# Attention over compressed blocks: softmax narrowed to the blocks a tile can see, and two engines' programs written out

### What is the reference?

```python
b, t, _ = h.shape                                  # 2, 1024; H = 16 heads, D = 128, M = 16
nb = t // M                                        # 64 compressed blocks
ck = rmsnorm(h.reshape(b, nb, M * HID) @ W_comp, k_norm_w)
blk_end = jnp.arange(nb) * M + (M - 1)
valid = blk_end[None, :] < pos[:, None]
c_scores = jnp.einsum('bhtd,bnd->bhtn', q, ck) * scale
c_out = attend(c_scores, valid[None, None], sink, ck, 'bhtn,bnd->bhtd')
...
sw_out = attend(sw_scores, sw_mask[None, None], sink, v_sw, 'bhts,bsd->bhtd')
ao = (c_out + sw_out).transpose(0, 2, 1, 3).reshape(b, t, G, H // G * D)
...
x = x + ga * attention
x = x + gb * ffn(layernorm(x) * (1 + cb) + sb)
```

### What was edited?

The softmax over blocks (mask-add, maximum, subtraction, exponential, sum, product with the reciprocal) runs over the sink and the blocks that the tile can see: 1 + 8, 1 + 16, up to 1 + 64 columns a head. The sink moves from column 64 to column 0, so that what is seen is one stretch. The first tile of a batch sees 8 blocks, in the scores too, where it had 64. The columns of the probabilities that stay unwritten are zeroed at the start of each batch, in both slots. The programs of ScalarE and GpSimd are written out for each body, since the widths differ from body to body; the loop is gone from the helper that lays out the steps, and with it the parts of the index arithmetic that served it.

```diff
@@ class At
-            self.live = not isinstance(m, int) or 0 <= m * UNROLL + self.c < GROUPS
-            self.starts_batch = isinstance(m, int) and m in FIRST_OF_BATCH and 0 <= self.c < GPT
-            self.blocks = NB
-            if isinstance(m, int) and not self.starts_batch:
-                self.blocks = PER * ((m * UNROLL + self.c) // GPT % TPB + 1)
+            self.live = 0 <= m * UNROLL + self.c < GROUPS
+            self.starts_batch = m in FIRST_OF_BATCH and 0 <= self.c < GPT
+            self.blocks = PER * ((m * UNROLL + self.c) // GPT % TPB + 1)
+            self.seen = slice(0, 1 + self.blocks)
@@ steps
-        ends = list(alone[1:]) + [BODIES]
-        for m, end in zip(alone, ends):
-            body(m)
-            if end > m + 1:
-                with engine.Fori(m + 1, end) as later:
-                    body(later)
+        for m in range(BODIES):
+            for r in range(UNROLL):
+                step(m, r)
@@ ScalarE
-            act.activation(cs[:, g.slot], cs[:, g.slot], ACT.Exp).then_inc(s["c_exp"], 1)
+            act.activation(cs[:, g.slot, :, g.seen], cs[:, g.slot, :, g.seen], ACT.Exp).then_inc(s["c_exp"], 1)
@@ VectorE
-            first = SLIDE if g.starts_batch else NB - g.blocks
+            first = NB - g.blocks
             mask = kons[:, K_CMASK:K_PERSIST].rearrange("p (u n) -> p u n", u=HG)[:, :, first:first + g.blocks]
-            dve.scalar_tensor_tensor(logits[:, g.j, :, 0:g.blocks], S_COMP[:, :, 0:g.blocks], LENGTH * SCALE, mask,
+            dve.scalar_tensor_tensor(logits[:, g.j, :, 1:1 + g.blocks], S_COMP[:, :, 0:g.blocks], LENGTH * SCALE, mask,
                                      ALU.mult, ALU.add).then_inc(s["c_log"], 1)
...
-            dve.tensor_reduce(cmx[:, g.slot], logits[:, g.j], AX.X, ALU.max).then_inc(s["c_max"], 1)
+            dve.tensor_reduce(cmx[:, g.slot], logits[:, g.j, :, g.seen], AX.X, ALU.max).then_inc(s["c_max"], 1)
...
-            dve.tensor_reduce(csm[:, g.slot], cs[:, g.slot], AX.X, ALU.add).then_inc(s["c_sum"], 1)
+            dve.tensor_reduce(csm[:, g.slot], cs[:, g.slot, :, g.seen], AX.X, ALU.add).then_inc(s["c_sum"], 1)
...
-        for sums, sinks, at in ((logits, sinkb, NB), (prob, sink_e, P)):
+        for sums, sinks, at in ((logits, sinkb, 0), (prob, sink_e, P)):
@@ GpSimd
-            pool.tensor_tensor(cs[:, g.slot], logits[:, g.j], cmx[:, g.slot].unsqueeze(2).broadcast_to([P, HG, NB + 1]),
+            pool.tensor_tensor(cs[:, g.slot, :, g.seen], logits[:, g.j, :, g.seen],
+                               cmx[:, g.slot].unsqueeze(2).broadcast_to([P, HG, 1 + g.blocks]),
                                ALU.subtract).then_inc(s["c_sub"], 1)
...
-            pool.tensor_tensor(pc[:, g.slot].rearrange("p (h n) -> p h n", h=HG), cs[:, g.slot, :, 0:NB],
-                               crs[:, g.slot].unsqueeze(2).broadcast_to([P, HG, NB]), ALU.mult
+            if g.starts_batch and g.j < 2:
+                pool.memset(pc[:, g.slot], 0.0).then_inc(s["c_zero"], 1)
+                wait(pool, "c_zero", g.j + 1 + 2 * FIRST_OF_BATCH.index(g.m))
+            pool.tensor_tensor(pc[:, g.slot].rearrange("p (h n) -> p h n", h=HG)[:, :, 0:g.blocks],
+                               cs[:, g.slot, :, 1:1 + g.blocks],
+                               crs[:, g.slot].unsqueeze(2).broadcast_to([P, HG, g.blocks]), ALU.mult
                                ).then_inc(s["c_nrm"], 1)
```

More of the change, by code:

```diff
@@ L974, in attention_programs @@
              "sc_mm merged tanhed exped w_masked w_sum w_rec p_nrm p_nrm3 pT_mm p_hi p_lo pm_hi pm_lo "
-             "c_log c_max c_sub c_exp c_sum c_rec c_nrm cT_mm cT_hi cT_lo "
+             "c_zero c_log c_max c_sub c_exp c_sum c_rec c_nrm cT_mm cT_hi cT_lo "
              "cv_mm ao_hi ao_lo wp_mm y_st x_done").split()
@@ L987, in attention_programs @@
     FIRST_OF_BATCH = (0, BODIES // BATCH)
-    EVERY = tuple(range(BODIES))
     PER = NB // TPB
@@ L1020, in loaded, with steps @@
             return (self.m + self.c // UNROLL) * per + per
-    def steps(engine, *operations, alone=(0,), after=None):
+    def steps(*operations, after=None):
         def step(m, r):
@@ L1029, in step @@
                     operation(g)
-        def body(m):
+        for m in range(BODIES):
             for r in range(UNROLL):
                 step(m, r)
-        ends = list(alone[1:]) + [BODIES]
-        for m, end in zip(alone, ends):
-            body(m)
-            if end > m + 1:
-                with engine.Fori(m + 1, end) as later:
-                    body(later)
         for r in range(DEPTH):
@@ L1192, in first_products @@
                         pe.matmul(bank[w][:], w_hi[:, PLACE[0], cols], norm["hT"][0][:, x, k], start=(k == 0 and x == 0), stop=False)
-        steps(pe, (0, query), (3, transpose_probs), (2, scores), (3, transpose_compressed), (4, project_first),
-              (1, transpose_query), (3, window_values), (4, project_second), (3, other_values), alone=EVERY,
+        steps((0, query), (3, transpose_probs), (2, scores), (3, transpose_compressed), (4, project_first),
+              (1, transpose_query), (3, window_values), (4, project_second), (3, other_values),
               after={2: first_transposes, 4: first_products})
@@ L1263, in weight_squares @@
         def weight_squares(g):
-            if g.c == 0 and since(g.m):
+            if g.c == 0 and g.m:
                 wait(act, "w_squared", CUTS * g.m)
@@ L1274, in weight_squares @@
                 act.activation(piece, piece.bitcast(I32), ACT.Square, bias=minus_zero[:, 0:1],
-                               accum_out=squares_w[:, bass.ds(g.m * CUTS + n, 1)]).then_inc(s["w_squared"], 1)
+                               accum_out=squares_w[:, g.m * CUTS + n:g.m * CUTS + n + 1]).then_inc(s["w_squared"], 1)
         def first_channels():
@@ L1288, in scalar @@
         load_words(0)
-        steps(act, (4, out_high), (3, probs_high), (0, squares), (3, compressed_high), (2, tanh), (2, exp), (0, weight_squares),
+        steps((4, out_high), (3, probs_high), (0, squares), (3, compressed_high), (2, tanh), (2, exp), (0, weight_squares),
               (1, query_high), (2, over_sum), (2, compressed_exp), after={3: first_channels})
@@ L1443, in first_normal_and_weights @@
             first_weights()
-        steps(dve, (4, out_low), (5, tile_out), (3, probs_low), (3, masked_low), (2, compressed_logits), (2, merge),
+        steps((4, out_low), (5, tile_out), (3, probs_low), (3, masked_low), (2, compressed_logits), (2, merge),
               (3, compressed_low), (2, compressed_max), (2, window_sum), (0, scale_query), (1, query_low), (2, compressed_sum),
-              alone=EVERY, after={0: first_flag, 1: first_statistics, 2: first_normal_and_weights, 3: first_low, 4: last_low})
+              after={0: first_flag, 1: first_statistics, 2: first_normal_and_weights, 3: first_low, 4: last_low})
     def gpsimd(pool):
@@ L1517, in first_deviation @@
             pool.tensor_tensor(norm["rstd"][:], norm["rstd"][:], norm["minus_half"][:], ALU.pow).then_inc(norm["rs"], 1)
-        steps(pool, (3, masked_high), (0, square_sum), (0, rsqrt), (2, compressed_less_max), (5, add_tile),
+        steps((3, masked_high), (0, square_sum), (0, rsqrt), (2, compressed_less_max), (5, add_tile),
               (2, over_sum_last), (0, rotate), (2, compressed_over_sum), (0, rotate_rest), after={1: first_deviation})
```

### What does the profiler show before the change?

How to read it: one execution, slowest core, us unless ns; L and a number is a source line. 1 busy time by engine, 2 the same in 40 slices (tenths; PEclk the granted TensorE clock), 3 DMA queues, 4 the chain that set the end, 5 groups by cost and what they waited for, 6 DMA issues and landing times. The chain is left out here.

```text
span 943.7 us, 16643 instructions
## 1 busy us (share of the span) xinstructions
PE 877.7 (93%) x5022; PEld 751.9 (80%) x5022; DVE 661.8 (70%) x1256; ACT 572.9 (61%) x1565; POOL 562.3 (60%) x759
## 2 busy tenths in 40 slices
PE   4988898789999999998999999999789999999996
PEld 4977776578888888887888888888667788888885
DVE  3564569689988999999989998899756343332313
ACT  0455554678888888887888888887455424224221
POOL 0166100779999999998899999998234222222222
PEclk9799899999999999999999999999899999999999
DMA  8667668213224133241251322422170020010101
GB/s 269 217 218 246 222 229 256 82 27 126 66 76 153 56 114 90 76 135 44 65 167 54 128 62 77 156 80 87 45 303 1 1 90 1 25 64 1 45 1 46
DMA packets 64372, 99.18 MB, mean 105 GB/s; under 512 B 15920, under 2 KB 44080, under 8 KB 61360
## 3 DMA queue, kind: packets, MB, share of 16 engines
q1 hardware_dynamic: 52176, 70.55, 23.2%
q10 hardware_dynamic: 12128, 27.71, 8.4%
HBM read 80.55 MB, written 26.35 MB: 113 GB/s over the span
## 5 line engine op out<-in xcount | busy, mean ns | idle before, releaser
L1059 PE MATMUL banks<-fold,aoT 128*128 128x512 f32 x768 | 204.8, 402 | 2.0 <-DVE aoT L1295 2.0
L1886 POOL TENSOR_TENSOR gus<-arena,gus 128x512 fp32r<-128x512 f32 x43 | 64.8, 1508 | 176.9 <-ACT gus L1788 176.9
L1059 PEld LDWEIGHTS banks<-fold,aoT 128*128 128x128 f32 x768 | 136.3, 190 | 25.2 <-DVE aoT L1295 2.4
L1852 DVE SCALAR_TENSOR_TENSOR arena<-banks,sg,arena 128x512 f32<-128x512 f32 x44 | 33.0, 751 | 128.7 <-ACT arena L1783 128.7
L1452 POOL TENSOR_TENSOR both<-pp,kons 64x512 fp32r<-64x512 f32 x64 | 104.2, 1629 | 0.2 <-ACT pp L1210 0.2
L1059 PE MATMUL banks<-k_st,qT 128*128 128x256 f32 (+6 forms) x768 | 103.6, 284 | 0.0
L1783 ACT ACTIVATE arena<-banks,sg 128x512 f32<-128x512 f32 x44 | 30.2, 687 | 119.8 <-PE banks L1742 119.8
L1059 PEld LDWEIGHTS banks<-k_st,qT 128*128 128x128 f32 x768 | 92.8, 191 | 0.5 <-DVE qT L1340 0.5
L1704 PE MATMUL banks<-w_hi,gus 128*128 128x512 f32 x352 | 87.2, 390 | 1.9 <-DVE gus L1857 1.1
L1742 PE MATMUL banks<-hT_even,w_hi 128*128 128x512 f32 x338 | 82.1, 393 | 5.9 <-issue 3.1
L1742 PE MATMUL banks<-hT_odd,w_hi 128*128 128x512 f32 x352 | 83.9, 390 | 0.0
(11 more groups left out here) (200 smaller groups left out, 2049.3 us busy)
## 6 DMA issues: line engine op xcount, KB each, us to landing
arena<-in_wq_blocks ACTq DMA_DIRECT2D x8, 1056.0 KB, 4.8
wq_words<-in_wq_blocks ACTq DMA_DIRECT2D x8, 1056.0 KB, 7.2
w_lo<-wq_words SPq DMA_DIRECT2D x11, 768.0 KB, 9.2
go_raw<-in_w_go SPq DMA_DIRECT2D x16, 512.0 KB, 6.3
k_st<-k_parts SPq DMA_DIRECT2D x32, 192.0 KB, 2.8
arena<-in_L_attn_h SPq DMA_DIRECT2D x32, 128.0 KB, 4.3
comp_raw<-in_w_comp SPq DMA_DIRECT2D x16, 256.0 KB, 4.2
v_st<-v_parts SPq DMA_DIRECT2D x32, 128.0 KB, 2.2
```

Source lines behind the costliest of these rows:

```text
L1059: last = pe.matmul(out, lhs[a], rhs[b], start=start and q == 0 and u == 0, stop=stop and q == n - 1 and u == 2)
L1852: dve.scalar_tensor_tensor(gu[:, n % 2], GU[2 * (n % 2) + 1][:], sg[:, 1, h:h + 1], gu[:, n % 2], ALU.mult, ALU.mult).then_inc(gued, 1)
L1886: pool.tensor_tensor(gus[:, n % 2, 1], gu[:, n % 2], gus[:, n % 2, 0].bitcast(F32), ALU.subtract).then_inc(gu_lo, 1)
```

### How fast was the old version?

| what | value |
|---|---|
| median of 3 runs | 950.86 us (946.28 to 951.05) |
| span of the profiled execution | 943.7 us |
| TensorE matmul busy | 877.7 us, 93% |
| VectorE busy | 661.8 us, 70% |
| ScalarE busy | 572.9 us, 61% |
| GpSimd busy | 562.3 us, 60% |

### Did it help?

The edit cost 0.73% of the run time.

| what | before | after |
|---|---|---|
| median of the repeated executions | 949.16 us (944.84 to 951.22, 8 runs) | 955.95 us (952.4 to 957.91, 8 runs) |
| ratio to before, with its 95% interval | 1 | 1.0073 (1.0046 to 1.0099) |
| span of the profiled execution | 943.7 us | 950.5 us |

The account below looks back on a forecast made before the run. The prediction took a nearly saturated TensorE to bound the attention stage, with waits for VectorE's scaled query at batch starts. From 950.9 us it took 5 us for batch starts and 3 us for other groups: 943 us, range 935 to 950.

Parts of the forecast that it names:

- TensorE is nearly saturated, and most of what is saved is off the path: Attention stage, 195 to 657 us: TensorE issues 156 main-line matmuls in 30 us; narrowing the softmax takes nothing from them.
- The start of a batch gains 5 us: Four groups in each of two batches, cut from 64 blocks to 8: 0.7 us a group on VectorE, 5 us counted.
- the other groups 3 us: The other 56 groups, 40 blocks on average: VectorE spared some 0.2 us each, of which 0.05 us comes through.
- GpSimd's subtraction and product shrink as well: GpSimd's two softmax operations at the start of a batch: an estimated 0.3 us saved in each at most.
- The strongest way to the other side: Written-out ScalarE and GpSimd programs fetched every group: 0.1 us stalls in 64 groups, 955 us; slower by over 0.5%: 0.06.
- The price of an element: VectorE's cost in the softmax operations, from two mask-add widths: 1.04 ns an element.

### Why was the prediction wrong?

The prediction was 943 us (935 to 950), 0.68 on faster; the kernel took 955.95 us against 949.16. The main cause: the narrowing made GpSimd's work shorter as well, so that in 24 of 61 groups GpSimd's high product (the high part of the probabilities times the window mask) started just ahead of VectorE's low product (the low part times the same mask), where before VectorE had come first. Both read SBUF, and VectorE then waited until GpSimd's product was done: its low product took 1.4 to 1.8 us in place of 0.7 to 1.25, and the group 8.17 us where the groups without such a collision took 7.51: 24 x 0.66 = 16 us. Making GpSimd wait for VectorE there, and nothing else, took the same 24 groups to 7.45 us and the changed kernel from 955.95 to 938.44 us.

- *TensorE is nearly saturated, and most of what is saved is off the path.* True of the kernel before, where TensorE issued 156 matmuls of its main line in 30 us. But it was read as a guarantee that the other engines have room. VectorE had none to spare for a stall of 1.1 us, and TensorE's waits for the query that VectorE scales rose from 7.1 to 17.2 us.
- *The start of a batch gains 5 us, the other groups 3 us, 8 us in all.* The runs without collisions fit this in size. With the wait added, the changed kernel took 938.44 us against 948.0 us of the kernel before on the same chip, 9.6 us less; by the intervals from one low product to the next, 5.2 us of it lie at the starts of the two batches and 4.4 us in the other groups. With the operations of GpSimd and ScalarE wide again it was 7.1 us less. Neither is the changed kernel alone, as the wait costs something where nothing collides. The collisions cost about twice that gain. The price of an element was right too: 1.04 ns a VectorE element was forecast, and the maximum fell from 424 to 192 ns over 224 elements.
- *GpSimd's subtraction and product shrink as well.* This is the step that failed. It was booked as a small saving, and that GpSimd would start what comes next sooner, and beside what, was put at nothing. The saving itself was a little larger than the 0.3 us named as the most: the subtraction fell from 641 to 256 ns and the product with the reciprocal from 614 to 243 ns. With these two and ScalarE's exponential at full width, the rest narrow, the kernel took 940.86 us and had no collision in 62 groups: the saving outside VectorE was the harm. GpSimd's share in it was not parted from ScalarE's.
- *The strongest way to the other side is fetching the written-out code, 955 us.* The time came out near 955, for another reason, and that is luck. The sum behind it doesn't give 955 either: 0.1 us in each of 64 groups is 6.4 us, which on top of 943 makes 949. With ScalarE's and GpSimd's programs written out in the kernel before and every width kept, it took 950.4 us, a ratio of 1.0018 (0.9979 to 1.0057).
- *What the rows showed and the prediction passed over.* The kernel before had the sign of it: an unchanged low product of 64 x 512 that took 0.68 us in some groups and 1.1 us in others, and a GpSimd operation of 0.74 us that took 1.23 us when it started 0.06 us behind it. A product whose length varies by 60% at one shape is being held by something.

The Trainium skill, "SBUF — State Buffer", section "Who interferes with whom", says that VectorE with two SBUF inputs contends with a GpSimd instruction that reads SBUF, and that the contention is an exclusive lock: whoever issues first has the shared pair of ports for the whole instruction, and the other fully blocks. The trace agrees in both directions: VectorE at 1.79 us beside GpSimd's 1.28, and GpSimd at 1.23 us beside VectorE's 0.68. The same section says that with at most one SBUF input, outside the modes that use both ports, VectorE doesn't contend. This agrees too: with the low product reading its data from PSUM, all of them took 682 to 684 ns, GpSimd ahead or not, and the kernel 932.93 us.

What stays open: reading the data from PSUM also frees GpSimd's other operations from the low product, so the 5.5 us between that run and the one with the wait are not divided further, and the intervals of the two ratios overlap. Low products of up to 1.24 us are left in the run with the wait (827 ns on average against a bare 683); in all 30 of over 0.75 us GpSimd was still at its last step of the query's rotation when they started, but this was not taken out by itself. A wait in the narrow tiles alone was not run. In the run with the wait everywhere, seven groups of the tiles with 40 or more blocks took 0.26 to 0.31 us longer than in the changed kernel, so as an estimate from these it would give another 2 us.

### What carries over to other kernels?

Before an operation on GpSimd is made shorter, look at what GpSimd starts next and which VectorE operation with two SBUF operands runs at that moment: the one that starts second loses what is left of the first, and a few hundredths of a microsecond decide which. Where VectorE is near the path, let it go first by a wait, or let it take one operand from PSUM if the values that it needs are there (here they were not: PSUM had the whole probability, not the low part). The wait was worth 17.5 us of 956 in the narrow kernel and cost 6.8 us of 948 in the wide one, so measure it in the kernel at hand. One shape with several durations in a profile is the sign to look for, before any change.

### What did the runs show of the hardware?

- A blocked instruction shows in the profile as a busy one: the low product's 1.79 us are 0.68 us of work and 1.1 us of waiting, and so VectorE's busy total hid the loss (661.8 us before, 662.4 after) though its reductions shrank.
- The exclusion goes on in turns. GpSimd's next instruction after a collision, an add of 4 columns, took 0.64 us in place of 0.20 and ended 0.06 us behind the delayed low product, in all 24 cases alike; its mean over the changed kernel was 370 ns, for 197 before.
- A narrower operand pays less on GpSimd than its width says: the subtraction took 620 ns at 260 columns, 411 ns at 132 and 256 ns at 36, so 1.63 ns a column over some 200 ns that stay.
